# Two DMA queues instead of one for a ring of input pieces: every second 6-tile piece is issued by ScalarE

## The diff under test

The odd pieces of 6 tiles (1, 3, 5, 7, 9, 11) are issued by ScalarE on its own DMA queue. Pieces 1 and 3 are issued at the start; in the loop, now written out for a ring round of 12 units, ScalarE issues the next piece for place 1 of the ring after its eighth unit of the round, and the one for place 3 after its twelfth, each behind its waits. SyncE issues the even pieces, the tail, `w_last` (now behind piece 10 in its queue) and the end. GpSimd waits for the pieces in the same order as before.

```diff
+        odd_in = [sem(f"odd_in_{q}") for q in (1, 3)]
...
+        def by_act(k):
+            return k < MAIN // PIECE and k % 2 == 1
...
             for k, n in enumerate(PIECES):        # GpSimd
-                pool.wait_ge(piece_in[k], 16)
+                if by_act(k):
+                    pool.wait_ge(odd_in[k % 4 // 2], 16 * (k // 4 + 1))
+                else:
+                    pool.wait_ge(piece_in[k], 16)
                 pool.sem_inc(tiles_in, n)
...
             for k, n in enumerate(PIECES):        # SyncE
                 last_tile = FIRST_TILE[k] + n - 1
+                if by_act(k):
+                    continue
...
-                if k == W_LAST_BEHIND:
+                if k == W_LAST_BEHIND - 1:
                     sp.dma_start(w_last[:, :, :], tiles(edge(1), LAST)).then_inc(w_last_in, 16)
...
+            def issue(r, q):                      # ScalarE
+                source = loop[0:MAIN * P * ROW].rearrange("(r q p j f) -> r q p j f", q=RING // PIECE, p=P, j=PIECE, f=ROW)
+                act.dma_start(xw[:, q * PIECE:(q + 1) * PIECE, :], source[r, q]).then_inc(odd_in[q // 2], 16)
+
+            def issue_next(r, q):
+                u = RING // UNIT * r + (q + 1) * PIECE // UNIT - 1
+                act.wait_ge(x_ready, UNIT * u + UNIT + 1)
+                act.wait_ge(dve_checked, used(u))
+                issue(r + 1, q)
+
+            issue(0, 1)
+            issue(0, 3)
             act.wait_ge(short_in, 16)
...
-            with act.Fori(0, MAIN // RING) as r:
-                with act.Fori(0, RING // DEEP) as i:
-                    for s in range(SLOTS):
-                        unit(RING * r, i, s)
+            with act.Fori(0, MAIN // RING - 1) as r:
+                for v in range(RING // UNIT):
+                    unit(RING * r, v // SLOTS, v % SLOTS)
+                    if v == 7:
+                        issue_next(r, 1)
+                issue_next(r, 3)
+            with act.Fori(0, RING // DEEP) as i:
+                for s in range(SLOTS):
+                    unit(MAIN - RING, i, s)
```

## The program it belongs to

```python
entities = jnp.einsum('be,le->bl', x, W)       # 1024 x 128
s = jnp.sum(x, axis=1)
s_safe = jnp.where(s != 0, s, 1.0)
scale = jnp.where(s != 0, 1.0 / s_safe, 1.0)
y = entities * scale[:, None]
```

## Baseline

| | |
|---|---|
| median of 3 runs | 146.76 us (146.71 to 146.83) |
| the profiled execution's own time | 146.51 us |
| its span in the trace | 144.5 us |
| TensorE busy | 106.5 us (74%) |
| ScalarE busy | 97.3 us (67%) |
| VectorE busy | 97.0 us (67%) |
| mean DMA rate over the span | 402 GB/s |
| chain that ended last | DMA 79%, TensorE 7%, ScalarE 5%, VectorE 3% |

### Profiler output for the unedited kernel

One profiled execution on the slowest core, in us unless ns is written; L12 is line 12 of the kernel. 1 busy time (PEld: TensorE's weight loads), 2 busy tenths in 40 slices (PEclk: granted clock), 3 DMA queues, 4 the chain that ended last, 5 costly groups with the idle time before them and its releaser, 6 DMA issues.

```text
span 144.5 us, 2881 instructions
## 1 busy us (share of the span) xinstructions
PE 106.5 (74%) x785; PEld 99.7 (69%) x785; DVE 97.0 (67%) x243; ACT 97.3 (67%) x72; POOL 4.1 (3%) x14
## 2 busy tenths in 40 slices
PE   0310899969596795959597695959588999999980
PEld 0310898868495785848596684849587988988960
DVE  0303659687574849578574849568479998998884
ACT  3204659586684849577584849578486987897991
POOL 1000000000000000000000000000000000000090
PEclk9999999999999999999999999999999999999998
DMA  6999999999999999999999999999999999999922
GB/s 199 398 421 436 436 421 444 413 444 413 452 406 459 398 459 406 452 413 467 413 452 406 452 413 444 429 429 436 406 427 418 412 422 424 408 417 393 387 92 77
DMA packets 5283, 58.13 MB, mean 402 GB/s; under 512 B 590, under 2 KB 1358, under 8 KB 3106
## 3 DMA queue, kind: packets, MB, share of 16 engines
q1 hardware_dynamic: 5282, 58.13, 95.5%
HBM read 57.60 MB, written 0.52 MB: 402 GB/s over the span
## 4 chain that ended last, share of the span: by engine, by line
DMA 79%; PE 7%; ACT 5%; DVE 3%; issue 2%; SPq 1%; DVEq 1%; ACTq 0%; POOLq 0%
DMA xw<-loop 79%; PE acc L432 7%; ACT x_ring L265 4%; SPq L203 1%; DVE dve_out L321 1%; DVE y_sum L380 1%; ACT x_ring L274 1%; DVEq L356 0%; DVE parts L314 0%; DVE row_sum L374 0%; SPq L196 0%; DVEq L355 0%; DVE parts L316 0%; DVE any_low L411 0%; DVE row_sum L377 0%
## 5 line engine op out<-in xcount | busy, mean ns | idle before, releaser
L432 PE MATMUL acc<-parts,x_ring 128*128 128x258 f32 (+1 forms) x744 | 100.9, 292 | 33.9 <-ACT x_ring L265 27.0
L432 PEld LDWEIGHTS acc<-parts,x_ring 128*128 128x128 f32 (+1 forms) x744 | 94.6, 195 | 39.9 <-issue 32.0
L265 ACT ACTIVATE x_ring<-xw 128x2048 fp32r x36 | 67.8, 1911 | 36.0 <-POOLq L186 26.1
L321 DVE SCALAR_TENSOR_TENSOR dve_out<-xw 128x1024 bf16 x46 | 56.1, 1220 | 0.0
L314 DVE CAST parts<-xw 128x256 fp32r (+1 forms) x56 | 15.1, 269 | 34.8 <-POOLq L186 25.6
L316 DVE TENSOR_TENSOR parts<-xw,parts 128x256 fp32r<-128x256 f32 (+1 forms) x56 | 21.2, 379 | 4.7 <-DVE parts L314 0.3
L274 ACT ACTIVATE x_ring<-xw 128x1024 fp32r x20 | 19.6, 1049 | 4.3 <-POOLq L186 4.3
L191 POOL TENSOR_SCALAR y<-y_sum,row_sum 128x128 f32<-128x128 f32 x6 | 3.7, 626 | 136.5 <-DVE row_sum L377 136.5
L287 ACT ACTIVATE x_last<-x_final 128x640 fp32r<-128x640 f32 (+2 forms) x9 | 5.8, 674 | 0.3
L432 PE MATMUL acc<-parts_last,x_last 128*128 128x258 f32 x40 | 5.6, 290 | 0.0
L432 PEld LDWEIGHTS acc<-parts_last,x_last 128*128 128x128 f32 x40 | 5.0, 189 | 0.5 <-ACT x_last L287 0.5
(11 more groups left out here) (19 smaller groups left out, 5.4 us busy)
## 6 DMA issues: line engine op xcount, KB each, us to landing
xw<-loop SPq DMA_DIRECT2D x12, 3456.0 KB, 26.2
xw<-loop SPq DMA_DIRECT2D x1, 2880.0 KB, 25.7
xw<-loop SPq DMA_DIRECT2D x1, 2304.0 KB, 25.5
xw<-loop SPq DMA_DIRECT2D x2, 1152.0 KB, 27.1
xw<-loop SPq DMA_DIRECT2D x4, 576.0 KB, 26.5
x_final<-ends SPq DMA_DIRECT2D x7, 320.0 KB, 18.2
xw<-loop SPq DMA_DIRECT2D x1, 1728.0 KB, 27.6
out<-y SPq DMA_DIRECT2D x3, 128.0 KB, 1.7
```

The costliest lines, as they stand in the source:

```text
L265: nc.scalar.activation(x_ring[:, slot(s):slot(s) + UNIT, :], xw[:, bass.ds(at, UNIT), 0:B], ACT.Copy).then_inc(x_ready, UNIT)
L321: return nc.vector.scalar_tensor_tensor(tiles(dve_out[0:rows, buf, 0:n * f // 2], n), low(words[:, :, 0:f // 2]), 0.0, low(words[:, :, f / ...
L432: return nc.tensor.matmul(acc[:, b, 0:N], x, parts, start=first, stop=last)
```

## Forecast, written ahead of the run

DMA was taken to bound the loop, with PE busy 22 of 30 us. PE's later end added 3.6 us to 146.8, giving 150.4 us, between 147.2 and 153.0, with a chance of 0.85 for slower.

## On the chip

New time over old: 1.0196, so slower.

| | before | changed |
|---|---|---|
| median | 146.74 us (146.66 to 146.83, 4 runs) | 149.61 us (149.29 to 150.14, 4 runs) |
| the profiled execution's own time | 146.51 us | 150.14 us |
| its span | 144.5 us | 148.4 us |
| TensorE / VectorE / ScalarE busy | 106.5 / 97.0 / 97.3 us | 106.8 / 97.5 / 98.0 us |
| mean DMA rate over the span | 402 GB/s | 392 GB/s |

The changed kernel is slower: the ratio is 1.0196, 95% interval 1.0179 to 1.0213, or 2.9 us by the medians. The profiled execution is the slowest of the four, so its span overstates the difference (3.9 us).

A forecast was written before the change was run, and what follows sets the result against it.

The forecast's parts named there:

- the mechanism that it named: At the end, PE loses its tail: piece 11 lands near 107.4 instead of 103.0 us, with 20 tail tiles ahead; adds 3.6 us.
- That a second queue brings no bandwidth: In the loop's DMA, a second queue feeds the same engines: no more than 432 to 433 GB/s, only another order of arrival.
- The staggered landing: From piece 5, issued near 41.5 us: even pieces land about 4.5 us before their pair's odd one would, odd ones 4.4 later.
- The two other cases that it named: Last pieces: taken in issue order, 11 lands at 103.0, 146.7 us (same time: chance 0.09); last pair only at 103, 5 to 6 us.
- The sum: PE's end: piece 11 done at 116.2, tail 22.1 us to 138.3, last matmuls 5.64 to 143.9 instead of 140.3: 3.6 us more.
- The first term: PE at piece 11: starts it at 109.6 and is done at 116.2 us, at 6.5 us a piece, instead of 111.8.
- DMA does not starve, and all bytes are in as before: Transfers over the whole loop: no loss of rate, all bytes in near 132 us for the last loop tile, as before.
- ScalarE's own price: ScalarE's loop: the issues and its wait for the check cost tenths of a us, in the slack.

## Looking back

### Why the prediction was right, and where its steps missed

The prediction was 150.4 us, slower by 3.6; measured were 149.6 us, slower by 2.9. Its direction held, and so did the mechanism that it named. A second cost, which it put at nothing, was there as well, and part of the nearness of its figures is luck.

**The main cause: the last pieces of the ring become usable late and in pairs, and TensorE can't make that good in the tail.** With only the last two odd pieces on the second queue the kernel took 151.1 us, 4.1 more than before, though all bytes came at the old rate (420 against 421 GB/s over 100 us) and the last loop tile was usable at 132.4 instead of 132.2 us. With half of the work for each tile left out, the same two pieces on the second queue cost nothing (146.89 against 146.87 us). So it is neither the transfers nor the queue that cost the time, but the work that stood before them and now stands behind. That work is mostly TensorE's, which was busy 39.3 of the 40 us from 98 to 138 (VectorE 36.4, ScalarE 35.8).

TensorE needs 21.7 us for the 20 tiles of the tail (1.085 us each), and they arrive over 29.2 us. In the kernel before, that gain was almost spent already: TensorE was done with piece 11 at 111.8 us, 8.8 us behind its landing, and from there to its last matmuls at 134.6 us it lost only 1.1 us beyond the 21.7. With the last two odd pieces on the second queue, pieces 10 and 11 landed together at 103.1 and 103.3 us, TensorE was done with them at 118.3 us, 15.0 us behind, and began its last matmuls 5.3 us later than before, at 139.9.

**That a second queue brings no bandwidth: right.** The mean fell from 402 to 392 GB/s. Both queues feed the same engines; the Trainium skill says so ("Trainium Kernel Development and Optimization", Key Constraints): DMAs from the several queues "all run on the same 16 DMA engines and interleave", and issuing from several saves only issue time. The trace agrees, and issue time was not short: an issue took 0.33 us and a piece 8.2 us of transfer.

**The staggered landing: right in shape.** The prediction had piece 5 issued near 41.5 us, because ScalarE issues it only behind two units of piece 2, and from there even pieces early within their pair and odd ones late. Piece 5 was issued at 44.3 us. Even pieces from 6 to 10 became usable 7.0 to 7.1 us later than before, odd ones from 5 to 9 8.7 to 8.8 us later, where 3.7 and 4.4 had been forecast; the lag of the transfers, below, is 2.6 us of that. Piece 11 was usable at 107.1 us (107.4 forecast), which is in part luck, since the forecast had no lag in it. And it was not piece 11 that put TensorE behind but piece 9, which came at 95.3 us, 8.7 later than before: from 97.6 us on TensorE waited nowhere more than 0.3 us, and piece 11 lay ready when TensorE came to it near 110.7.

**The two other cases that it named.** If the DMA engines had taken the pieces in the order of issue, piece 11 would have landed at 103.0 and the time stayed at 146.7 us; piece 11 came at 107.1, and the time was 149.6 us. For both of the last pair landing only at 103 us it had said 5 to 6 us. With pieces 9 and 11 alone on the second queue that happened, and it cost 4.1 us.

**The sum.** TensorE was forecast to be done with piece 11 at 116.2, with the last loop tile at 138.3 and with its last matmuls at 143.9 us. By the trace they were 117.2, 138.9 and 143.9. The first term was 1.0 us too small; the 20 tail tiles took 21.7 instead of 22.1 and the last matmuls 4.96 instead of 5.64, since their inputs lay ready. The exact 143.9 is these errors cancelling. These rows are from an execution of 150.14 us, 0.5 above the median.

**"DMA does not starve, and all bytes are in as before": wrong.** By 60 us 1.1 MB less had come, 2.6 us of transfer, and the last loop tile was usable at 135.2 us instead of 132.2. In the kernel before, the last matmuls began 2.4 us behind that tile. So in this execution that lag alone would have put them at 137.6 us, where the work that TensorE was behind put them at 138.9: the forecast came near with one of two causes left out.

The lag begins at the start. The short first tile, in rows of 378 KB / 84 = 4.5 KB, shares the engines with rows of piece 1, which are six times as long: it was in at 10.7 us instead of 4.6, and piece 0 behind it at 27.2 us, where 21 had been forecast. Held back until the short tile had landed, pieces 1 and 3 let it land at 4.8 us and piece 0 at 17.0. The Trainium skill has the rule ("DMA: Bandwidth & Descriptors", Queues, rings and completion order): each engine takes turns between its queues packet by packet; the landing of the short tile at 10.7 us agrees with it. Over the first 35 us the engines moved 392 GB/s instead of 403, which is 0.4 MB. The other 0.7 MB were lost behind that, between 37 and 49 us above all (371 GB/s instead of 433). Since piece 0 was late, its place in the ring came free late, and from 38.5 to 44.3 us piece 4 was the only one in flight. That alone is not the reason: with only pieces 1, 3, 5 and 7 on the second queue piece 4 was the only one in flight for just as long, and between 37 and 49 us the engines moved 406 GB/s. Why this execution lost more is not shown. What the lag costs by itself was measured with only pieces 1, 3, 5 and 7 on the second queue: 147.93 us, 0.9 more than before.

**What stays open** is how exactly the two costs share the 2.9 us. They overlap: a TensorE that is behind doesn't feel transfers that are late by less. With the last pieces back on the first queue 0.9 us of the 2.9 remained, so they account for about 2.0. With most of the lag taken away instead (pieces 1 and 3 issued behind the short tile, the last loop tile 0.5 us late) 1.7 us remained, by the median of four runs from 147.6 to 149.7 us. So the late last pieces are the larger part; a sum of two terms would be wrong. Taking the first pieces off the second queue made it worse (151.1 us): there pieces 10 and 11 came at 103.1 and 103.3 us instead of 101.8 and 107.1, and TensorE, which had caught up by then, had both of them ahead of it. It was not tried to issue piece 5 sooner, which the written order of ScalarE's loop forbids.

**ScalarE's own price: nil.** The forecast was tenths, hidden in the slack. With its loop, its waits and its issues kept but only 64 bytes in each, the kernel took 146.69 us against 147.01.

### What to carry to other kernels

If the engines of a transfer are already full, a second queue doesn't add bytes, it reorders them: pieces that are used one after the other should then also arrive one after the other, and in one queue they do. Before pieces are spread over queues, compare the work that will stand behind the last landing (two pieces, if two land together) with what the consumer can gain until the end (the time in which the rest arrives, less the time that it takes to work it off). Where the work is larger, the difference is paid at the end. Here one piece already used up that gain, so most of the second was paid for. A short, urgent transfer beside long rows that nobody needed yet landed 6 us later, so such rows are better issued behind it.

### What the runs showed of the hardware

- Two queues on the same engines: a small transfer of 378 KB landed at 10.7 us beside a queue of long rows and at 4.6 to 4.8 us without it.
- In the changed kernel the engines counted as fully busy between 37 and 49 us (share 0.98) but moved 371 GB/s, where the kernel before moved 433 at a share of 1.01: the busy share didn't show this loss, GB/s did.
- TensorE's clock: behind idle gaps of 1.7 us, as the kernel before has them, the granted clock stayed at 1.00 (2.4 GHz). Behind a gap of 3.43 us 32 matmuls took 5.50 us instead of 4.09, and between 81 and 85 us the mean granted clock was 0.58, mostly the level of 1.2 GHz. That loss was made good before the end: TensorE waited again, 0.97 us at 89.1 and 1.07 us at 96.5. With half the work the mean between 90 and 120 us was 0.67 and 0.79, and both kernels took 146.9 us.
